# A transformer block's opening on one chip: transfers reordered, W in four pieces, dummy matmuls and engine lists redrawn

### What does this kernel compute?

```python
def ffn(x):                       # W, b, lora_A, lora_B, gate_w, gate_b; 8 experts of rank 16, top 2
    base = x @ W.T + b
    logits = x @ gate_w.T + gate_b
    topk_logits, topk_idx = top_k(logits, 2)
    gates = softmax(topk_logits)
    xA = einsum('nd,erd->ner', x, lora_A)
    delta_all = einsum('ner,eor->neo', xA, lora_B)
    return base + sum(take(delta_all, topk_idx) * gates)

def attn(x):
    q, k, v = split(rms(x) @ w_qkv.T, 3)
    w = exp(rms(k))
    y = sigmoid(rms(q)) * (cumsum(w * v) / (cumsum(w) + 1e-6))     # along the sequence
    u, g = split(y @ w_swiglu.T, 2)
    return x + u * silu(g) @ w_out.T

x = x + 0.5 * ffn(layernorm(x))
x = x + attn(layernorm(x))
x = x + 0.5 * ffn(layernorm(x))
```

### What does the change do?

LoRA-A with the gate becomes the second transfer and tile 1 the third; tile 2 moves behind W and tile 3 behind LoRA-B. W comes in four transfers of 256 KB, one for each block of 128 rows, in place of two of 512 KB, and its products wait for each block by itself. LoRA-A is one transfer that is split in two halves. Six of the twelve dummies are left: four ahead of tile 0, one behind its transpose and one behind the first two products with W. The norms of tiles 0, 1 and 2 are made by VectorE (`dve_norm1`) instead of ScalarE. Pieces go to other staging places, so K and V wait for fewer splits; which engine makes which low part changes; and the lists of all engines are new up to about tile 1 on TensorE and a little further on the others.

```diff
-PIECE_END = [KT * AG, KT * AG + HALF, O_B, O_K] + [O_K + (i + 1) * HALF for i in range((RES - O_K) // HALF)]
+PIECE_END = [HALF // D * AG, KT * AG] + [KT * AG + (kt + 1) * D for kt in range(KT)] + [O_K]
+PIECE_END += [O_K + (i + 1) * HALF for i in range((RES - O_K) // HALF)]
...
-STAGING = 4
-
-DVE_PIECES = (0, 1, 5, 7, len(PIECE) - 1)
+W_PIECE, B_PIECE = 2, 2 + KT
+K_PIECE, V_PIECE, Q_PIECE = (B_PIECE + 1 + 2 * i for i in range(3))
+STAGE_AT = [("raw0", 0), ("raw0", PIECE_END[0])] + [("skip", kt * D) for kt in range(KT)] + [("raw1", 0)]
+STAGE_AT += [("raw0", 0), ("raw1", D), ("body", 0), ("body", HALF), ("raw0", 0), ("raw1", D)]
+STAGE_AFTER = {K_PIECE: 1, Q_PIECE: K_PIECE, Q_PIECE + 1: K_PIECE + 1}
+
+DVE_PIECES = (0, 1, 4, 5, 8, 10, 11, 12)
...
 PE_STAGE1 = (
-    "warm:0 warm:1 warm:2 warm:3 warm:4 T1:0 warm:5 warm:6 T1:1 warm:7 warm:8 warm:9 warm:10 warm:11 AGh:0  "
-    "AGl:0 Whha:0 AGh:1 T1:2 AGl:1 Whhb:0 Wlha:0 Wlhb:0 Whla:0 TG:0 Whh:1 Wlh:1 Whlb:0 WBh:0 WBl:0 TG:1  "
-    "Whl:1 WBh:1 WBl:1 Bhh:2 Ahh:2 Bhl:2 T1:3 T2:0 Blh:2 Ahl:2 Alh:2 Bhh:3 Bhl:3 Khha:0 Ahh:3 Ahl:3 Alh:3  "
...
+    "warm:0 warm:1 warm:2 warm:3 T1:0 warm:4 AGh:0 AGl:0 T1:1 Whh0:0 Whh1:0 warm:5 Whl0:0 Wlh1:0 Wlh0:0 Whh0:1 "
+    "Whh2:0 Whl1:0 AGh:1 Whl1:1 AGl:1 Whl2:0 TG:0 Wlh2:0 Wlh1:1 Whl3:0 Wlh3:0 Wlh0:1 Whh3:0 Whl0:1 WBh:0 T1:2 "
+    "Whh1:1 WBl:0 Wlh3:1 Whl2:1 Wlh2:1 Whh3:1 TG:1 Whh2:1 Whl3:1 Ahh:2 Bhh:2 Bhl:2 WBh:1 Ahl:2 WBl:1 T1:3 T2:0 "
...
 DVE_STAGE1 = (
-    "st1:0 st1:1 st1:2 T1lo:0 T1lo:1 lo:0 lo:1 choice:0 gating:0 choice:1 TGlo:0 gating:1 st1:3 TGlo:1 x1:0  "
...
+    "st1:0 norm1:0 lo:0 lo:1 T1lo:0 st1:1 norm1:1 choice:0 gating:0 T1lo:1 lo:4 lo:5 st1:2 TGlo:0 norm1:2 "
+    "choice:1 gating:1 x1:0 st2:0 st1:3 TGlo:1 T1lo:2 x1:1 st2:1 choice:2 T2lo:0 gating:2 T1lo:3 lo:8 TGlo:2 "
...
 ACT_STAGE1 = (
-    "norm1:0 T1hi:0 norm1:1 T1hi:1 hi:0 hi:1 norm1:2 hi:2 ex:0 hi:3 TGhi:0 ex:1 TGhi:1 T1hi:2 hi:4 norm1:3  "
...
+    "hi:0 hi:1 T1hi:0 hi:2 hi:3 ex:0 hi:4 T1hi:1 hi:5 hi:6 TGhi:0 ex:1 T1hi:2 hi:7 TGhi:1 hi:8 norm2:0 norm1:3 "
...
 POOL_STAGE1 = (
-    "rstd1:0 rstd1:1 rstd1:2 lo:2 bias:0 lo:3 resid1:0 resid1:1 resid1:2 lo:4 resid1:3 lo:6 rstd2:0 rstd1:3  "
...
+    "rstd1:0 lo:2 lo:3 rstd1:1 lo:6 bias:0 resid1:0 resid1:1 rstd1:2 rstd2:0 resid1:2 lo:7 rstd1:3 lo:9 rstd1:4 "
...
 SP_STAGE1 = (
-    "x:0 x:1 x:2 piece:0 piece:1 piece:2 gbias:0 piece:3 const:0 bias:0 x:3 piece:4 piece:5 piece:6 x:4  "
-    "piece:7 piece:8 piece:9 x:5 x:6 x:7 rec:0 rec:1")
+    "x:0 lora:0 x:1 gbias:0 piece:2 piece:3 piece:4 piece:5 x:2 piece:6 x:3 bias:0 piece:7 piece:8 piece:9 "
+    "piece:10 x:4 const:0 piece:11 piece:12 x:5 x:6 x:7 rec:0 rec:1")
...
+            elif name == "lora":
+                sp.dma_start(raw[0][:, 0:KT * AG], resident[:, 0:KT * AG]).then_inc(staged[1], 16)
...
             for kt in range(KT):
+                if n == 0 and kt % 2 == 0:
+                    pe.wait_ge(S["res_hi_ready"], kt // 2 + 1)
+                    piece_lo_wait(pe, kt // 2)
...
+                if matrix == "W" and half:
+                    pe_weight_wait(pe, kind, W_PIECE + int(half))
...
+        def dve_norm1(dve, n):
+            dve.wait_ge(S["stats1"], n + 1)
+            if n:
+                dve.wait_ge(S["t_done1"], n)
+            dve.tensor_scalar(norm[1][:, :], x0[n % len(x0)][:, :], mv_of[1][n % 2][:, 0:1], -1.0,
+                              ALU.subtract, ALU.mult).then_inc(S["norm1"], 1)
```

More of the change, by code:

```diff
@@ L120 @@
 PE_TAIL = (
[4 rows of a table removed]
[4 rows of a table added]
 DVE_TAIL = (
-    "x2:0 st:0 norm:0 x2:1 st:1 Tlo:0 norm:1 x2:2 st:2 norm:2 choice:0 Tlo:1 Tlo:2 x2:3 st:3 norm:3 gating:0  "
-    "choice:1 gating:1 TGlo:0 Tlo:3 choice:2 gating:2 TGlo:1 choice:3 gating:3 x3:0 x3:1 TGlo:2 TGlo:3 x3:2  "
-    "x3:3 x3:4")
+    "x2:0 st:0 norm:0 x2:1 st:1 Tlo:0 norm:1 x2:2 st:2 norm:2 choice:0 Tlo:1 Tlo:2 x2:3 st:3 norm:3 gating:0 "
+    "choice:1 gating:1 TGlo:0 Tlo:3 choice:2 gating:2 TGlo:1 choice:3 gating:3 x3:0 x3:1 TGlo:2 TGlo:3 x3:2 x3:3 "
+    "x3:4")
 ACT_TAIL = (
@@ L312, in build_program @@
         x_loaded = [sem(f"x{i}_loaded") for i in range(len(x0))]
-        staged = [sem(f"staged{i}") for i in range(STAGING)]
+        staged = [sem(f"staged{i}") for i in range(len(PIECE))]
         raw_loaded = [sem(f"raw{i}_loaded") for i in range(2)]
         out_stored = sem("out_stored")
-        staging = [raw[0], raw[1], skip_all, body_all]
+        staging = {"raw0": raw[0], "raw1": raw[1], "skip": skip_all, "body": body_all}
         def piece_in(part, i):
-            if i > 2:
+            if i >= B_PIECE:
                 a, b = PIECE[i]
@@ L323, in piece_in @@
             blocks = res[:, part, 0:O_B].rearrange("p (k c) -> p k c", k=KT)
-            return blocks[:, :, 0:AG] if i == 0 else blocks[:, (i - 1) * KT // 2:i * KT // 2, AG:AGW]
+            if i >= W_PIECE:
+                return blocks[:, i - W_PIECE, AG:AGW]
+            return blocks[:, i * KT // 2:(i + 1) * KT // 2, 0:AG]
         def staged_piece(i):
[L327 to L331, removed]
+            (a, b), (name, at) = PIECE[i], STAGE_AT[i]
+            rows = staging[name][:, at:at + b - a]
+            return rows if i >= W_PIECE else rows.rearrange("p (k c) -> p k c", k=KT // 2)
         def apart(eng):
@@ L418, in sp_piece @@
         def sp_piece(sp, i):
[L419 to L423, removed]
+            if i in STAGE_AFTER:
+                sp.wait_ge(S["res_hi_ready"], STAGE_AFTER[i] + 1)
+                for earlier in range(STAGE_AFTER[i] + 1):
+                    if i == K_PIECE or earlier == STAGE_AFTER[i]:
+                        piece_lo_wait(sp, earlier)
+            (a, b), (name, at) = PIECE[i], STAGE_AT[i]
+            sp.dma_start(staging[name][:, at:at + b - a], resident[:, a:b]).then_inc(staged[i], 16)
         def sp_record(sp, f):
@@ L547, in pe_bank_free, with pe_weight_wait @@
                     pe.wait_ge(S["eq_ready"], m)
+        def pe_weight_wait(pe, kind, piece):
+            if kind == "hl":
+                piece_lo_wait(pe, piece)
+            else:
+                pe.wait_ge(S["res_hi_ready"], piece + 1)
         def pe_stage1(pe, name, n):
@@ L560, in pe_stage1 @@
             elif name == "AGh":
-                if n == 0:
-                    pe.wait_ge(S["res_hi_ready"], 1)
-                    piece_lo_wait(pe, 0)
                 pe_lora_a_hi(pe, 1, n)
@@ L581, in pe_stage1 @@
                 matrix, kind, half = name[0], name[1:3], name[3:]
-                kts = {"": range(KT), "a": range(KT // 2), "b": range(KT // 2, KT)}[half]
+                kts = {"": range(KT), "a": range(KT // 2), "b": range(KT // 2, KT),
+                       **{str(kt): range(kt, kt + 1) for kt in range(KT)}}[half]
                 if kind == "hh" and half in ("", "a"):
                     pe_bank_free(pe, matrix, n)
[L585 to L590, removed]
+                if matrix == "W" and half:
+                    pe_weight_wait(pe, kind, W_PIECE + int(half))
+                elif n == 0 or n == PRE and matrix == "Q":
+                    pe_weight_wait(pe, kind, {"K": K_PIECE, "V": V_PIECE, "Q": Q_PIECE}[matrix] + (half == "b"))
                 k = 1 if matrix == "W" else 2
@@ L611, in pe_stage1 @@
                 if n == 0:
-                    pe.wait_ge(S["res_hi_ready"], 4)
-                    piece_lo_wait(pe, 3)
+                    pe.wait_ge(S["res_hi_ready"], B_PIECE + 1)
+                    piece_lo_wait(pe, B_PIECE)
                 pe_lora_b(pe, 1, n, 0)
@@ L789, in act_piece @@
         def act_piece(act, i):
-            act.wait_ge(staged[i % STAGING], 16 * (i // STAGING + 1))
+            act.wait_ge(staged[max(i, 1)], 16)
             act_hi(act, piece_in(0, i), staged_piece(i), "res_hi_ready")
@@ L1064, in dve_stage1 @@
                 dve_stats(dve, 1, n, x0[n % len(x0)][:, :])
+            elif name == "norm1":
+                dve_norm1(dve, n)
             elif name == "T1lo":
```

### What does the profiler show before the change?

One profiled execution on the slowest core, in us unless ns is written; L12 is line 12 of the kernel. 1 busy time (PEld: TensorE's weight loads), 2 busy tenths in 40 slices (PEclk: granted clock), 3 DMA queues, 4 the chain that ended last, 5 costly groups with the idle time before them and its releaser, 6 DMA issues.

```text
span 271.4 us, 4134 instructions; the slowest of 8 cores (269.9 to 271.4 us)
## 1 busy us (share of the span) xinstructions
PE 266.6 (98%) x1393; PEld 227.0 (84%) x1393; DVE 168.8 (62%) x404; ACT 110.3 (41%) x207; POOL 86.6 (32%) x161
## 2 busy tenths in 40 slices
PE   8899999999999999999999999999999999999996
PEld 7879998888888988899888888888888888888885
DVE  3578687563878878977833553435544553378973
ACT  3637564452546565566532343332442441112110
POOL 4299879687654564600000000000000000028300
PEclk9999999999999999999999999999999999999999
DMA  6986421006001100303333312333212300000003
GB/s 155 271 231 155 146 57 37 3 2 216 17 0 49 70 2 1 117 2 114 119 116 118 116 24 94 116 116 116 75 47 112 116 2 0 1 0 0 2 39 116
DMA packets 6067, 20.98 MB, mean 77 GB/s; under 512 B 928, under 2 KB 1184, under 8 KB 6048
## 3 DMA queue, kind: packets, MB, share of 16 engines
q1 hardware_dynamic: 6048, 20.73, 24.6%
HBM read 19.68 MB, written 1.05 MB: 76 GB/s over the span
## 4 chain that ended last, share of the span: by engine, by line
PE 95%; DMA 3%; SPq 1%; ACT 0%; DVE 0%; issue 0%
PE bank_pair L476 16%; PE bank_u L476 8%; PE side_b L476 8%; PE bank_pair L685 4%; PE bank_pair L688 4%; PE bank_pair L686 4%; DMA raw<-resident 3%; PE bank_g L456 3%; PE bank_pair L456 3%; PE bank_u L456 3%; PE side_b L456 3%; PE side_b L458 3%; PE bank_pair L458 3%; PE bank_pair L457 3%; PE bank_u L458 3%; PE bank_g L458 3%
## 5 line engine op out<-in xcount | busy, mean ns | idle before, releaser
L1314 POOL TENSOR_TENSOR skip<-skip,half_bias 128x512 f32<-128x512 f32 x4 | 5.1, 1292 | 126.9 <-DVE body_tok L956 126.9
L476 PE MATMUL bank_pair<-res,xt_hi 128*128 128x512 f32 (+2 forms) x160 | 35.2, 352 | 0.3 <-ACT res L787 0.3
L476 PEld LDWEIGHTS bank_pair<-res,xt_hi 128*128 128x128 f32 x160 | 26.1, 188 | 3.7 <-ACT res L787 0.6
L933 DVE TENSOR_TENSOR res<-raw,res 128x512 fp32r<-128x512 f32 (+2 forms) x34 | 24.0, 734 | 3.0 <-ACT res L787 3.0
L787 ACT ACTIVATE res<-raw 128x512 fp32r<-128x512 f32 (+2 forms) x36 | 23.4, 682 | 1.3 <-DMA raw<-resident 1.2
L1157 DVE SCALAR_TENSOR_TENSOR hid<-hid,bank_pair 128x512 f32<-128x512 f32 x8 | 5.5, 687 | 22.3 <-ACT hid L911 22.2
L476 PE MATMUL bank_pair<-res,xt_lo 128*128 128x512 f32 (+2 forms) x80 | 18.3, 350 | 0.0
L787 ACT ACTIVATE h_hi<-hid 128x512 fp32r<-128x512 f32 x12 | 7.6, 632 | 24.6 <-DVE hid L1163 24.6
L476 PE MATMUL bank_u<-res,xt_hi 128*128 128x512 f32 x64 | 17.3, 400 | 0.0
L476 PE MATMUL side_b<-res,xt_hi 128*128 128x512 f32 x64 | 17.3, 400 | 0.0
L1157 DVE SCALAR_TENSOR_TENSOR hid<-hid,bank_g 128x512 f32<-128x512 f32 x8 | 5.5, 686 | 18.5 <-ACT hid L911 18.4
(11 more groups left out here) (330 smaller groups left out, 742.3 us busy)
## 6 DMA issues: line engine op xcount, KB each, us to landing
raw<-stream SPq DMA_DIRECT2D x16, 768.0 KB, 5.0
raw<-resident SPq DMA_DIRECT2D x5, 512.0 KB, 6.0
x<-x_rows SPq DMA_DIRECT2D x8, 256.0 KB, 3.3
skip<-resident SPq DMA_DIRECT2D x2, 512.0 KB, 7.3
out_rows<-skip SPq DMA_DIRECT2D x3, 256.0 KB, 2.1
body_tok<-resident SPq DMA_DIRECT2D x1, 512.0 KB, 5.2
raw<-resident SPq DMA_DIRECT2D x1, 272.0 KB, 6.8
body_tok<-resident SPq DMA_DIRECT2D x1, 256.0 KB, 9.7
```

What stands on the lines that cost most here:

```text
L476: last = pe.matmul(acc, part[:, kt * P:(kt + 1) * P], res[:, weight, o + kt * step:o + kt * step + width], start=kind == "hh" and kt == 0, ...
L933: dve.tensor_tensor(lo, src, f32(hi), ALU.subtract).then_inc(S[ready], 1)
```

### How fast was the old version?

| | before |
|---|---|
| median of 3 runs | 272.82 us |
| the profiled execution's own time | 273.26 us |
| its span in the profile | 271.4 us |
| TensorE busy (PE) | 266.6 us, 98% |
| VectorE busy | 168.8 us, 62% |
| ScalarE busy | 110.3 us, 41% |
| GpSimd busy | 86.6 us, 32% |

### What did the forecast say?

TensorE was taken to bound the kernel, with time to win only ahead of 12 us. A gain of 1.35 - 0.1, less 0.1 for waits, gave 272.82 - 1.15 = 271.7 us, range 270.4 to 273.2 us.

### Did it help?

New time over old: 1.0038, so close to no change.

The kernel became slower: 274.05 us (median of 26 runs, 272.40 to 275.94) against 272.87 us for the kernel before on the same chips, a ratio of 1.0038 with a 95% interval of 1.0022 to 1.0055, so about 1 us more. The forecast was 271.7 us. In a few runs of most kernels the cores of one or both dies show a granted clock of 0.81 to 0.91 and the time is 304 to 308 us; ratios and counts of core spans leave these runs out, medians do not.

The account below looks back on a forecast made before the run.

Parts of the forecast that it names:

- Dropping dummies shortens nothing alone, the time is in when W can be used: TensorE ahead of 12 us: last five dummies (2.40 us) are filler while LoRA-A and W arrive; only earlier W wins time.
- By about 12.1 us TensorE has five W products in hand, 1.35 us of work: TensorE's opening: tile 0's first five W products, 1.35 us at 1.08 us for four, done before tile 1's high part.
- From 12.1 us the list is dense, and tile 1's gate costs 0.1 us: TensorE after 12.1 us: no gaps; tile 1's gate on VectorE comes at about 18 us, such waits costing 0.1 us.
- The strongest other side: the clock falls and costs 6.5 us: TensorE pauses 8 to 12 us, 24 W products take twice 0.27 us: 278.2 us; slower by over 2% has chance 0.02.

### Why was the prediction wrong?

**The main cause.** The time is that of the slowest of eight cores, and in 20 of 28 executions at least one core was late: it ended at 271.8 us or more (272.3 us in the median) where the others took 270.4 us. With a late core the execution took 274.2 us in the median, without one 272.6 us, a little less than the kernel before. Most late cores start with a meeting of two engines. The changed kernel puts tile 1's norm on VectorE at 7.9 to 8.7 us, about when GpSimd begins its first low part of W, and tenths of a microsecond, core by core, decide which starts first. Where it is GpSimd, the norm took 1.37 and 1.55 us instead of 0.49, and TensorE's pause ahead of tile 1's transpose grew from 0.74 us to 1.62 and 1.80 us. With one word of GpSimd's list moved, so that it starts behind the norm, the late core spans fell from 13% to 3%, those with a lowered clock from 13% to 2%, and the time from 274.05 to 273.01 us. With the norms of tiles 1 and 2 on ScalarE it was 272.94 us, and with three dummies more as well 272.11 us, no late core, faster than the kernel before at 272.69 us.

**How a held-up norm makes a core late.** It costs about 1 us at the transpose. By itself that is nearly absorbed: one such core kept its clock, did not meet GpSimd again, and ended at 270.8 us. The second microsecond comes in one of two ways. In the changed kernel it was the clock, which fell to 1.2 GHz behind the pause: such a core ended at 272.3 us, and 27 of the 29 late core spans had a lowered clock. With three dummies more the clock never fell, but on the two late cores of the traced execution VectorE then met GpSimd a second time at 13 us, its low parts of W took 2.38 us instead of 1.28, and they ended at 272.1 and 272.3 us. So 12 of 96 core spans were late with the clock up throughout, and the median was 273.94 us.

**Dropping dummies shortens nothing alone, the time is in when W can be used.** That dropping them saves nothing is right, but the prediction took the dummies for filler. They keep TensorE's clock up: the kernel before with six fewer of them took 275.45 us, 2.8 us more. The Trainium skill (TensorE: Matmul & The Clock Gate, "What's actually happening") says that the clock has two states and follows how busy the array has lately been; the traces agree, with a granted clock of 0.50 in the stretches behind a pause and 1.00 further on.

**By about 12.1 us TensorE has five W products in hand, 1.35 us of work.** This held, with a smaller size. On the six on-time cores the five were done at 11.72 us on average, while the kernel before began its first W product at 11.66 us on average over its eight cores. The five are 1.16 us at the pace of 0.231 us from start to start that both traces have, so about 1.1 us were in hand. The prediction divided the 1.08 us of four products, which holds the tail of the last one, by four.

**From 12.1 us the list is dense, and tile 1's gate costs 0.1 us.** This is the step that failed, twice over. Its sum has no term for the norms moved to VectorE, nor for GpSimd being in VectorE's way: on late cores tile 1's gate came at 19.5 to 19.6 us, 2 us behind the 17.6 us of the others, and these cores set the time. And even the on-time cores kept only 0.4 us of the 1.1: TensorE's first product for LoRA-B near 43 us began at 42.74 us on average, against 43.11 us before. The missing 0.7 us went into waits that the kernel before did not have or had shorter. TensorE's weight loads waited 0.2 to 0.5 us at 18 us for tile 1's gate, 0.5 to 0.7 us at 19 us for VectorE's sum of a tile (0.2 us before), and 0.4 us at 32 us for a norm whose statistics stood behind VectorE's low part of K, which took 3.2 us instead of 1.2 because GpSimd was in one. Putting that low part earlier moved the wait to 28 us and gained nothing (274.37 us, against 273.94 us with the three dummies more alone). The forecast also read one typical core from the slowest core's rows, where the time is the worst of eight.

**The strongest other side: the clock falls and costs 6.5 us.** The mechanism came true, its size did not. The clock stayed down for a few microseconds, not through all 24 products, and a core with the fallen clock was 1.4 us longer with the norms on ScalarE and 1.5 us longer beside a core with the same held-up norm in the changed kernel. Taking away the clock's fall alone left most of the loss (273.94 us), for the second meeting came in its place; taking away the held-up norm alone brought 272.94 and 273.01 us; only both together beat the kernel before. The sum's remark that 278.2 us would be "hardly over 2%" is off as well, it would be 1.97%, just under.

**What stays open.** The only timelines are of one execution of each kernel, and in that of the changed kernel just one of the two late cores had the held-up norm. The other (core 4) had an undisturbed norm and a pause of 1.18 us for ScalarE's high part of W's second block, then the low clock, and ended at 272.2 us. How the 29 late core spans divide between the two is not known beyond the fall from 13% to 3%. Why the clock fell behind a pause of 1.62 us on one core and stayed up behind one of 1.80 us on another is not known either.

### What carries over to other kernels?

Before an instruction moves to VectorE, look at what GpSimd runs at that moment: price it once alone and once behind GpSimd's whole instruction, and if tenths decide which is first, count on the worse case: a meeting that made 13% of the cores late here made 20 of 28 executions slow. Before dummies are dropped, ask whether the pause that they leave is closed too. Read the spans of all cores before the trace of one: two groups of spans with little between can mean a race between engines, not a longer path.

### What did the runs show of the hardware?

- A VectorE `TENSOR_SCALAR` of 128x512 float32 in SBUF took 0.49 us alone and 1.00 to 1.55 us where GpSimd's `TENSOR_TENSOR` (1.27 us) had started up to 0.6 us earlier; a `TENSOR_TENSOR` of 128x1024 took 3.1 to 3.3 us instead of 1.22 behind one of GpSimd's of 2.4 us. They ended 0.3 and 1.1 us behind the other, so at most about 0.2 us of them ran beside it.
- TensorE's clock fell behind pauses of 1.0 to 2.1 us between short matmuls, and on some cores, one with a pause of 1.8 us, it did not; the price was 1.4 to 1.5 us on a core in the new order. In the kernel before with six dummies fewer the core spans were 270.2 us in the median with the clock up, 272.0 us where the mean clock was 0.992 to 0.994, and 273.4 us at 0.986 or 0.987.
